# One block for the dense layer, the weight preparation and the first half of the attention, and expert matrices that arrive one by one

**Profiler page.** The page is one execution under the profiler, slowest core; times in us unless marked ns, Lnnn a source line. Parts: engine busy times, 40 slices in busy tenths (PEclk is TensorE's granted clock), DMA queues, the critical chain, the costliest instruction groups (busy, mean ns, idle before and its releaser), DMA issues. The chain is left out here.

```text
span 1156.5 us, 20362 instructions
## 1 busy us (share of the span) xinstructions
PE 1066.6 (92%) x6338; PEld 921.1 (80%) x6338; DVE 786.2 (68%) x1743; ACT 392.3 (34%) x768; POOL 427.5 (37%) x408
## 2 busy tenths in 40 slices
PE   5999999999999993599994899999999989899996
PEld 4899999999998993477773688888888878777875
DVE  5688887887878673556764477777777757663755
ACT  3645554463646331242210222222222212342210
POOL 2846454463645430074474000000000000088875
PEclk8999999999999995699997899999999989899998
DMA  9354563675466238463573715152454241275554
GB/s 266 98 191 161 171 207 127 192 181 199 125 181 194 102 139 202 131 187 96 181 222 111 259 51 183 55 188 70 173 187 172 72 169 47 85 151 86 85 114 91
DMA packets 115475, 170.70 MB, mean 148 GB/s; under 512 B 17200, under 2 KB 89520, under 8 KB 115248
## 3 DMA queue, kind: packets, MB, share of 16 engines
q1 hardware_dynamic: 95408, 122.19, 34.5%
q0 software_dynamic: 19968, 47.23, 14.2%
HBM read 98.24 MB, written 71.14 MB: 146 GB/s over the span
## 5 line engine op out<-in xcount | busy, mean ns | idle before, releaser
L1714 PE MATMUL wide<-expert_ring,xsT 128*128 x852 | 232.5, 409 | 7.0 <-POOLq L1696 5.5
L1714 PEld LDWEIGHTS wide<-expert_ring,xsT 128*128 128x128 f32 x852 | 153.2, 192 | 35.3 <-issue 8.0
L1773 ACT ACTIVATE gsT<-bank 128x512 fp32r<-128x512 f32 x71 | 42.6, 600 | 255.7 <-PE bank L1733 255.7
L1601 POOL DMA_DIRECT2D expert_ring<-experts_scratch x24 | 17.0, 714 | 285.1 <-issue 285.1
L1714 PEld LDWEIGHTS bank<-expert_ring,gsT 128*128 128x128 f32 x852 | 111.8, 188 | 6.6 <-issue 0.3
L1714 PE MATMUL bank<-expert_ring,gsT 128*128 x852 | 113.8, 282 | 0.1
L1826 DVE TENSOR_TENSOR h<-wide,expert_bias 128x512 f32<-128x512 f32 x71 | 49.1, 692 | 81.5 <-PE wide L1714 80.6
L1256 POOL DMA_INDIRECT slot_rows_scratch<-ring,slot x64 | 67.7, 1057 | 69.1 <-DVE slot L1561 48.4
L1242 POOL DMA_INDIRECT first_half<-slot_results_scratch,slot x32 | 52.1, 1628 | 89.1 <-DMA first_half<-x_scratch 80.3
L444 POOL TENSOR_TENSOR folded_matrix<-fold,folded_matrix 128x512 fp32r<-128x512 f32 x48 | 63.9, 1339 | 39.8 <-ACT folded_matrix L636 37.0
L460 PE MATMUL wide<-xnT,w 128*128 128x512 f32 x234 | 60.5, 400 | 0.0
(11 more groups left out here) (279 smaller groups left out, 2407.0 us busy)
## 6 DMA issues: line engine op xcount, KB each, us to landing
experts_scratch<-folded_matrix SPq DMA_DIRECT2D x24, 1024.0 KB, 5.2
expert_ring<-experts_scratch POOLq DMA_DIRECT2D x24, 1024.0 KB, 7.4
raw<-in_expert_weights SPq DMA_DIRECT2D x24, 512.0 KB, 7.2
xs_ring<-slot_rows_scratch SPq DMA_DIRECT2D x71, 128.5 KB, 2.1
slot_results_scratch<-ys_ring SPq DMA_DIRECT2D x71, 128.0 KB, 2.1
slot_rows_scratch<-zeros SPq DMA_DIRECT2D x23, 385.5 KB, 7.1
ring<-xn_scratch SPq DMA_DIRECT2D x32, 257.0 KB, 3.3
xn_scratch<-xb SPq DMA_DIRECT2D x16, 512.0 KB, 7.3
```

Source lines behind the costliest of these rows:

```text
L1714: ins = mm(o, parts[i], moving, start=(first and q == 0), stop=(last and q == 2))
L1773: return nc.scalar.activation(o, i, ACT.Copy)
```

**Starting point.**

| what | before |
|---|---|
| median of 3 runs (lowest, highest) | 1159.03 us (1158.61, 1160.38) |
| profiled execution, its span | 1158.17 us, 1156.5 us |
| TensorE (PE) busy | 1066.6 us, 92% |
| VectorE (DVE) busy | 786.2 us, 68% |
| GpSimd (POOL) busy | 427.5 us, 37% |
| ScalarE (ACT) busy | 392.3 us, 34% |
| DMA | 170.70 MB, mean 148 GB/s |

**Reference program.**

```python
x = L0_attn_x                                  # 4 x 1024 x 256
xn = layernorm(x)
x = x + attn0(xn) + ffn0(xn)                   # the dense layer
xn = layernorm(x)
x = x + attn1(xn) + moe(xn)

# attn0: q, k, v = xn @ Wq, xn @ Wk, xn @ Wv; causal softmax(q k^T / 16) @ v,
#        layer norm of (out + v), @ Wfc + bfc
# ffn0:  relu(xn @ W1 + b1) @ W2 + b2, with 1,024 hidden columns
# attn1: x = ln(x); qk, v, gate = silu of products with Wqk (64), Wv (512), Wg (512);
#        four heads qk * gamma + beta, turned by position; in groups of 64 rows
#        relu(q k^T / 64 + bias)^2 @ v; plus lin_q @ (lin_k^T @ v / n);
#        ln((gate * out) @ Wo + bo)
# moe:   softmax(x @ Wg) picks 2 of 8 experts for each row;
#        y_e = (silu(x W1 + b1) * (x W3 + b3)) W2 + b2, each W with a rank-16 addition A, B;
#        the sum of the two, weighed by the normalised scores
```

**Patch.**

- The dense layer, the preparation and the first half of the attention are one block with no barrier between them. The parts became functions, and `AHEAD` says behind which unit of the last dense turn how many units of the attention follow on an engine.
- The dense layer takes the sequences in the order 2, 3, 0, 1 (`OF`). The rows of its last two turns stay in SBUF (`u`) and the first half uses them there.
- The preparation became units of the attention's lists: `LC` loads, `SD`, `BP`, `WH`, `WL`, `FB`, `OF`. Its raw weights take the place of the dense layer's `pT` once the last scores are done. All tiles of the attention get places in rooms that the dense layer's tiles leave.
- The lists of the first half are new. The chain `CH` and its product `CN` come later in them, and on GpSimd all scatters come before `YS:8`, and the first expert's matrices (`LE`) behind them.
- Each of an expert's three matrices has a semaphore of its own, and the bias comes in two parts. From the third expert on the first two matrices are loaded as soon as the hidden products of the expert before last are taken, and the third once its outputs are taken.
- The rows of both sequences of the second half are loaded during the expert block.

```diff
+OF = (2, 3, 0, 1)
...
-        layer0(nc, io, keep, scr, psum)
...
-        route(nc, io, keep, scr, psum)
...
+        dense, old = layer0(nc, io, keep, scr, psum, ctx)
         with ExitStack() as held:
...
+            tile_rooms(nc, keep, old)
+            keep["expert_in"] = [[held.enter_context(nc.semaphore(f"expert_in{i}_{m}")) for m in range(3)] for i in range(2)]
+            first = attention(nc, io, keep, scr, psum, 0, out, held, dense)
+            with nc.Block() as block:
+                def both_stages(engine, handle):
+                    unit, end = first[engine](handle)
+                    units = iter(attention_order(0, engine))
+                    ahead = {(BATCH - 1, kind, int(n)): int(k) for kind, n, k in
+                             (a.split(":") for a in AHEAD[engine].split())}
+
+                    def follow(u):
+                        for _ in range(ahead.get(u, 0)):
+                            unit(next(units))
+
+                    dense[engine](handle, follow)
+                    for un in units:
+                        unit(un)
+                    end()
...
+AHEAD = {
+    "tensor": "FC:7:1 RT:0:3 RT:1:2 RT:2:2 RT:3:1",
+    "scalar": "LT:7:3 EL:11:6 RT:0:1 RT:2:2 RT:3:4",
+    "vector": "N1:0:1 X1:2:2 W2:7:3 X1:3:2 N1:2:4 N1:3:2 F1:0:2 TK:0:14",
+    "gpsimd": "",
+    "sync": "LW:5:1 SM:5:1",
+}
...
     "tensor": """
-        CN:0 UT:0 UT:1 VV:0 UT:2 UT:3 QR:0 QK:0 VV:1 GA:0 VV:2 VV:3 GA:1 QR:1 QK:1 VV:4 VV:5 KT:0 VV:6 GA:2 VV:7
...
+        UT:0 UT:1 BP:0 BP:1 UT:2 BP:2 QK:0 UT:3 QR:0 VV:0 QK:1 QR:1 VV:1 VV:2 GA:0 GA:1 CN:0 KT:0 VV:3 VV:4 GA:2
...
     "vector": """
-        CH:0 CH:1 CH:2 CH:3 CH:4 UT:0 UT:1 CH:5 CH:6 VV:0 CH:7 VV:1 UT:2 UT:3 RS:0 QC:0 VV:2 VV:3 HA:0 HB:0 VV:4
...
+        SD:0 UT:0 WL:0 OF:0 UT:1 FB:0 WL:1 FB:1 OF:1 FB:2 WL:2 UT:2 QC:0 UT:3 RS:0 HA:0 HB:0 CH:0 VV:0 VV:1 RS:1
+        QC:1 HA:1 CH:1 VV:2 VV:3 HB:1 CH:2 VV:4 CH:3 VV:5 CH:4 VV:6 VV:7 CH:5 CH:6 CH:7 AT:0 AT:1 OO:0 OO:1 OO:2
...
     "gpsimd": """
-        SC:0 SC:1 SC:2 SC:3 SC:4 SC:5 SC:6 SC:7 SC:8 SC:9 SC:10 SC:11 SC:12 YS:0 YS:1 SC:13 YS:2 SC:14 SC:15
-        SC:16 SC:17 YS:3 SC:18 SC:19 LE:0 LE:1 YS:4 YS:5 YS:6 YS:7 SC:20 LE:2 SC:21 SC:22 SC:23 SC:24 SC:25 YS:8
-        SC:26 SC:27 YS:9 LE:3 SC:28 YS:10 YS:11 YS:12 YS:13 SC:29 YS:14 SC:30 YS:15 SC:31
+        SC:0 SC:1 SC:2 SC:3 SC:4 SC:5 SC:6 SC:7 YS:0 SC:8 YS:1 SC:9 SC:10 SC:11 SC:12 SC:13 SC:14 SC:15 SC:16
+        SC:17 YS:2 SC:18 YS:3 SC:19 SC:20 YS:4 SC:21 YS:5 SC:22 YS:6 SC:23 YS:7 SC:24 SC:25 SC:26 SC:27 SC:28
+        SC:29 SC:30 SC:31 YS:8 YS:9 LE:0 YS:10 YS:11 LE:1 YS:12 YS:13 LE:2 YS:14 YS:15
...
+            if kind == "LC" and n == 0:
+                sp.wait_ge(*dense["scores_done"])
+                sp.dma_start(cols[:], io["cols1"]).then_inc(c_in, 16)
+                for name, _ in WEIGHTS1:
+                    sp.dma_start(raw[name][:], io[name].rearrange("(c p) n -> p c n", p=P)).then_inc(w_in, 16)
...
+                if n % 4 == 0 and half == 0:
+                    act.wait_ge(*dense["r2_ready"](2 + b))
+                    act.wait_ge(*dense["routed"](2 + b))
+                    dense["stored"](act, 2 + b)
...
             for e in range(E):
-                if e == 1:
-                    load_expert(pool, io, keep, scr, e)
+                if e:
+                    of = expert_of_rank(pool, keep, e)
                 if e >= 2:
 
                     end = pool.value_load(keep["rank_end"][0:1, e - 2:e - 1], min_val=0, max_val=SLOTS_T)
+                    hold(pool, loader_held, h_taken, end + 2)
+                for m in (0, 1):
+                    if e:
+                        load_expert_part(pool, io, keep, scr, e, m, of)
...
                     hold(pool, loader_held, y_taken, end + 2)
-                    load_expert(pool, io, keep, scr, e)
-                pool.wait_ge(keep["expert_in"][e % 2], 64 * (e // 2 + 1))
-                pool.sem_inc(expert_ready, 1)
+                    load_expert_part(pool, io, keep, scr, e, 2, of)
+                    arrived(e, 2)
...
-            load_rows(sp, keep, scr, "u", 1, 0)
+            for b in range(NB):
+                load_rows(sp, keep, scr, "u", 1, b)
```

More of the change, by code:

```diff
@@ L1 @@
+import math
 import numpy as np
@@ L34 @@
 MASKED = -3.0e38
+NB = BATCH // 2
+GATED = 4
+RINGS = 4
+ROUND = 8
+SENT = 4
 WEIGHTS1 = (("wqk1", 4 * QK), ("wv1", H1), ("wg1", H1))
@@ L173, in build @@
         keep["attention_steps"] = [0]
+        keep["late_in"], keep["chain_in"] = sem("l1_late_in"), sem("chain_consts_in")
         for n in "ux":
-            keep[f"{n}_in"] = sem(f"{n}_in")
-        route(nc, io, keep, scr, psum)
+            keep[f"{n}_in"] = sem(f"l1_{n}_in")
+        dense, old = layer0(nc, io, keep, scr, psum, ctx)
         with ExitStack() as held:
[L179 to L185, removed]
@@ L186, in build @@
-        attention(nc, io, keep, scr, psum, 1, out, nc.sbuf_usable_end)
-def layer0(nc, io, keep, scr, psum):
-    ctx = ExitStack()
+            tile_rooms(nc, keep, old)
[14 more added lines that the diff above has]
+                    end()
+                block.sync(lambda sp: both_stages("sync", sp))
+                block.gpsimd(lambda pool: both_stages("gpsimd", pool))
+                block.tensor(lambda pe: both_stages("tensor", pe))
+                block.scalar(lambda act: both_stages("scalar", act))
+                block.vector(lambda dve: both_stages("vector", dve))
@@ new lines, in build, with one_stage @@
+            moe(nc, io, keep, scr, psum)
+        with ExitStack() as held:
+            second = attention(nc, io, keep, scr, psum, 1, out, held)
+            with nc.Block() as block:
+                def one_stage(engine, handle):
+                    unit, end = second[engine](handle)
+                    for un in attention_order(1, engine):
+                        unit(un)
+                    end()
+                block.sync(lambda sp: one_stage("sync", sp))
+                block.gpsimd(lambda pool: one_stage("gpsimd", pool))
+                block.tensor(lambda pe: one_stage("tensor", pe))
+                block.scalar(lambda act: one_stage("scalar", act))
+                block.vector(lambda dve: one_stage("vector", dve))
@@ new lines, in tile_rooms @@
+def tile_rooms(nc, keep, old):
+    a = Room(nc, *old["weights"])
+    keep["gT"] = a.take("gT", [P, GATED, 512])
+    keep["v"] = a.take("v1", [P, TPB, H1])
+    keep["lkT"], keep["lkv"] = a.take("lkT", [P, TPB, P]), a.take("lkv", [P, H1])
+    keep["att"], keep["attw"] = a.take("att", [P, TPB, P]), a.take("attw", [P, 2, 4, P])
+    keep["ln2_w"], keep["ln2_b"] = a.take("ln2_w", [P, DIM]), a.take("ln2_b", [P, DIM])
+    keep["y"] = a.take("y1", [P, 4, DIM])
+    a = Room(nc, *old["columns"])
+    keep["bias"], keep["slot"] = a.take("distance_bias", [P, P]), a.take("slot", [P, TOPK, TILES], I32)
+    keep["tile_rank"] = a.take("tile_rank", [P, SLOTS_T], I32)
+    keep["rank_expert"], keep["rank_end"] = a.take("rank_expert", [P, E], I32), a.take("rank_end", [P, E], I32)
+    keep["sty"], keep["mvy"] = a.take("sty", [P, 2, 6]), a.take("mvy", [P, 4, 2])
+    keep["vey"], keep["rsy"], keep["half"] = a.take("vey", [P, 2]), a.take("rsy", [P, 4]), a.take("half1", [P, 1])
+    a = Room(nc, *old["pT"])
+    chain = (a.at, 11 * 1024)
+    keep["raw"] = {n: a.take(f"{n}_raw", [P, DC, w]) for n, w in WEIGHTS1}
+    keep["spread"] = a.take("spread", [P, DC, P])
+    keep["before"], keep["ones"] = a.take("before", [P, P]), a.take("ones", [P, P])
+    keep["iota8"], keep["iotaT"] = a.take("iota8", [P, E]), a.take("iotaT", [P, SLOTS_T])
+    keep["bv"], keep["bo"], keep["cols1"] = a.take("bv", [P, H1]), a.take("bo", [P, DIM]), a.take("cols1", [P, 18])
+    a = Room(nc, *chain)
+    for n in ("chosen1", "chosen2", "chosen", "tot", "within"):
+        keep[n] = a.take(n, [P, TILES, E])
+    keep["cum"] = a.take("cum", [P, 2, TILES, E])
+    keep["te"], keep["ti"] = a.take("te", [P, 6, E]), a.take("ti", [P, 2, E], I32)
+    keep["per_tile"] = a.take("per_tile", [P, SLOTS_T * E])
+    keep["rank"], keep["chosen_by"] = a.take("rank", [P, 3, E]), a.take("chosen_by", [P, E, E])
+    keep["last_rank"], keep["slotf"] = a.take("last_rank", [P, 1]), a.take("slotf", [P, TOPK, TILES])
+    keep["tilef"] = a.take("tilef", [P, SLOTS_T])
+    a = Room(nc, *chain)
+    keep["expert_bias"] = a.take("expert_bias", [P, 2, BIASES])
+    a = Room(nc, *old["v"])
+    keep.update({n: a.take(n, [P, 2, DC, w], F32R) for n, w in WEIGHTS1})
+    keep["wo1"] = a.take("wo1", [P, EC, DIM])
+    keep["turn"] = Room(nc, *old["xp"]).take("turn", [P, 2, SEQ])
+    keep["uT"] = Room(nc, *old["xnT"]).take("uT", [P, 2, DC, SEQ], F32R)
+    keep["xs_ring"] = Room(nc, *old["xnT"]).take("xs_ring", [P, ROUND, ROW])
+    a = Room(nc, *old["hT"])
+    keep["offset"], keep["x"] = a.take("offset", [P, 2, SEQ]), a.take("x1b", [P, TPB, DIM])
+    keep["headA"], keep["headB"] = a.take("headA", [P, SEQ]), a.take("headB", [P, SEQ])
```

(229 more changed lines are left out.)

2220 lines of the change are left out of this document (1027 added, 1193 removed).

**Effect.** The edit saved 4.1% of the run time.

The changed kernel takes 1112.23 us (median of 4 runs, 1110.71 to 1114.14) against 1159.35 us before: a ratio of 0.9594, 95% interval 0.9574 to 0.9613. That is 47 us less, inside the predicted range and 6 us under the predicted time. The profiled execution has a span of 1109.4 us, with TensorE busy 1052.9 us (95%).

The account below looks back on a forecast made before the run. TensorE, busy 92% of the span, was taken to set the time almost everywhere except at seams between blocks. The sum was 1159 - 31 - 9 - 1 = 1118 us, range 1104 to 1134.

Parts of the forecast that it names:

- The first seam: Dense layer to attention: early loaded, folded weights and no barrier, store or reload fill TensorE's idle time; 31 us credited.
- the rows that stay on chip: Dense layer to attention: third dense turn's rows taken from SBUF, so no store or reload precedes transposes; within the 31 us.
- The second seam: Attention to experts: scatters finish before the last statistics, so their landing drops out; VectorE's tail, barrier and load stay; 9 us.
- The experts: Matrices arriving one by one, with the second half's rows loaded early, act where TensorE is already full: about 1 us.
- The way to a slower kernel: Late routing chain makes scatters and first expert's load outlast the first half by 45 us: about 1163 us; slower 0.05.

**Why the prediction was right in sum and wrong in two of its terms.**

The kernel became 47 us faster mainly because TensorE no longer stands still between the dense layer and the attention: 34.7 us of the difference of the profiled spans lie ahead of the first expert slot. Another 10.6 lie in the expert stage, where one stall went. The forecast was 41 us: 31 for the seam between dense layer and attention (the first), 9 for the seam between attention and experts (the second), 1 for the experts and the early rows of the second half. Measured were 35, 0 and 11, and 2 behind the experts. That the two wrong terms cancelled, and the sum came within 6 us, is luck.

- **The first seam, forecast 31 us, was right in size, and in part of its causes.** The step said that loading the weights early, folding them between the dense layer's last units and dropping barrier, store and reload fill TensorE's idle time. From 440 to 480 us TensorE worked 13.5 us before and 38.8 after, and the granted clock, 0.50 to 0.67 there before, was 1.00 from 450 us. Undone piece by piece, each on top of the last, issuing attention units between the last dense ones (the interleaving) was worth 11.6 us (1123.87 without it), the early loads 7.6 (1131.50), the missing barriers and drained stores 5.5 (1137.03), and the later place of the routing chain 9.6 (1146.61). These 34.4 us account for the seam. The first three, which the forecast had named, are 24.7 of them. What the last three are worth in another order was not measured, and the first two are entangled: with the loads early and the interleaving undone, a store of the last dense rows took 7.7 us to land instead of 3.0, and TensorE stood 4.5 us behind it.
- **A piece that the forecast did not count** is the place of the routing chain, 9.6 us. Before, TensorE's attention list began with the product of the chosen experts and VectorE's with the chain. TensorE waited 7.3 us there, of which 4.8 were still VectorE's work for the preparation, and then 4.8 us more for rows that VectorE split behind the chain. The forecast read this idle time as the weights' and the barrier's, so that its 31 us came near the measured 35 partly by luck.
- **The forecast counted the rows that stay on chip among the causes.** With both sequences loaded again from memory, in good time, the kernel took 1114.55 us, 2.3 more than the changed kernel and hardly apart from it, so this cause is worth a few us at most. Whether the shared block could have been placed in memory without keeping them was not tried.
- **The second seam, forecast 9 us, failed.** The step said that the scatters' landing drops out while VectorE's tail stays as it is. The landing did drop out: from VectorE's last instruction to the slot loads 9.9 us became 2.2. But the tail from TensorE's last product grew from 8.1 us to 16.3. The same order of GpSimd that finished the scatters first made VectorE wait 4.73 us for two reciprocal roots queued behind them, while GpSimd itself waited 5.42 us for rows to scatter. With these two small instructions moved ahead of the last two scatter units the tail fell to 10.2 us, the seam from 20.69 to 15.30 us, and the kernel to 1106.96. So the order of these instructions is most of the longer tail; the 2.1 us that stay were not taken apart.
- **The experts, forecast 1 us because TensorE was already full there, gained 10.6.** A mean hid one stall: at the last switch TensorE waited 5.5 us for all three matrices, and the clock then fell, so 20 us held 73 matmul records in place of 128, an estimated loss of 8.6 us (55 / 128 of 20 us). With the matrices taken together again the kernel took 1121.95 us, the wait 6.6 us and the expert stage 363.2 us in place of 353.4, so the stall is 9.8 of the 10.6. With separate semaphores, but the loads started as late as before, it took 1113.82 us and the wait was 0.3 us: the separate waits are enough. Whether the earlier loads alone would be was not run.
- **The way to a slower kernel,** scatters and the first expert's load outlasting the first half by 45 us, did not come about: the slot loads followed VectorE's last instruction by 2.2 us. The 1163 us given for it are the forecast sum plus 45; with the first seam's gain alone, as its sentence has it, they would be 1159 - 31 + 45 = 1173.

The Trainium skill, "TensorE: Matmul & The Clock Gate", Part 1: The HAM clock gate, says that "the default state is throttled, and activity releases the throttle". The traces agree: before the change the granted clock was 0.50 where TensorE worked 0.94 and 2.83 of 10 us; after it TensorE was busy for the whole of 440 to 450 us at a mean of 0.66, and from 450 to 480 us the clock was 1.00. So a busy window can still run at the lower clock. A stall's price is therefore read from the work that two windows hold, and not from the idle time alone.

**What to carry to other kernels.**

Read a seam as a chain of tails: name what ends last, and then ask what ends last once that is gone, since an engine that goes through its list in order hands its own wait to whoever stands behind it. In a stage that is full on average look for single long waits, and count the work done in the windows around them. Waiting for each part of a load only when it is needed can remove a stall with no load started earlier. And where two wrong terms of a forecast cancel, or a term comes out by a cause it did not name, the right total teaches nothing about them: undo the pieces one by one.

**What the runs showed of the hardware that was not expected.**

A single wait of 5.5 us for the matrices took the granted clock to a mean of 0.66 in the 10 us window in which it ended, and with such a wait put back the expert stage took 9.8 us more. From VectorE's last instruction of a block to the first load issued in the next one 2.2 us passed (599.8 to 602.0), the issue of the last store and the barrier included. Two barriers put back, with the stores waited for and the preparation's loads behind a barrier, cost 5.5 us in all. A store of the last dense rows took 7.7 us to land right behind two loads and 3.0 us without them.
